# A graph-attention layer with residual and layer norm: the second tile turned by TensorE alone, a re-ordered opening, and from the third tile on each product begun with its flipped half

## The edit

Tile 1 gets no DMA-turned span and four flipped pieces. From tile 2 on, product(t) first multiplies the flipped part of t, then flips t+1, then multiplies the DMA-turned part of t; the flips of tile 1 stand inside and behind product(0). ScalarE now copies out the flipped pieces of tile t right after the exponential and the fp16 copy of the same tile t, and no longer after the exponential of tile t+1; VectorE follows in the same way. The opening is re-ordered: ScalarE sums the squares of five groups of x, VectorE those of three (before three and five), the identity is loaded by the first queue behind W, the transposed magnitudes, the weights of s and the d rows are computed at other places, and the first two tiles' masks, leaky relu, exponential and copies stand at other places between the pairs of h. Semaphores are renamed to suit. The core of the diff (the parts left out are those semaphores and the waits on them, and the buffer that tile 1's fp16 rows lay in, which goes):

```diff
@@ -25,7 +25,7 @@
     KB = F // P
     HG = 4
     NG = NT // HG
-    SA = 3
+    SA = 5
     GC = HG * P
     TP = 2
     NP = NT // TP
...
@@ -43,8 +43,8 @@
-    TURNS = [2 if t < 2 or t >= NT - 3 else 1 for t in range(NT)]
-    FLIPS = [0 if n == 2 else 3 if t % 6 == 5 and t < NT - 6 else 2 for t, n in enumerate(TURNS)]
+    TURNS = [2 if t < 1 or t >= NT - 3 else 0 if t == 1 else 1 for t in range(NT)]
+    FLIPS = [(4, 3 if t % 6 == 5 and t < NT - 6 else 2, 0)[n] for t, n in enumerate(TURNS)]
     WIDE = [N - n * FC if n else DC for n in FLIPS]
...
@@ -228,6 +226,7 @@
         @block.sync
         def _(sp):
             sp.dma_start(w_sb[:], W.rearrange("(b p) k -> p b k", p=P)).then_inc(w_in, 16)
+            sp.dma_start(ident[:], identity).then_inc(ident_in, 16)
             for g in range(NG):
                 ts = slice(g * HG, (g + 1) * HG)
                 sp.dma_start(x_sb[:, ts, :], x_v[:, ts, :]).then_inc(x_in[g], 16)
...
@@ -280,10 +276,8 @@
             load(3)
             for t in range(NT):
                 turn_hi(t)
-                if t == 1:
-                    load(NS)
                 turn_lo(t)
-                if 1 <= t < NT - NS:
+                if t < NT - NS:
                     load(t + NS)
                 if t >= 5:
                     store(t - 5)
...
@@ -365,24 +358,29 @@
             def squares(g):
                 act.wait_ge(x_in[g], 16)
-                nc.scalar.activation(sq_act[:, g], x_sb[:, g * HG:(g + 1) * HG, :], ACT.Square,
+                if g >= 4:
+                    act.wait_ge(xsq_act_done, g - 3)
+                nc.scalar.activation(sq_act[:, g % 4], x_sb[:, g * HG:(g + 1) * HG, :], ACT.Square,
                                      accum_out=xsq[:, g:g + 1]).then_inc(xsq_act_done, 1)
             squares(0)
             act.wait_ge(wT_ready, 1)
             nc.scalar.copy(wT[:, :, 0:F], pre[1][:, 0:KB * F].rearrange("p (b f) -> p b f", b=KB)
                            ).then_inc(wT_copied, 1)
-            nc.scalar.copy(wT[:, :, F], tp[2][:, 0:KB]).then_inc(wT_copied, 1)
             for g in range(NG):
                 act.wait_ge(xT_ready, g + 1)
                 part, u = xT(g * HG)
                 nc.scalar.copy(part[:, u:u + HG, :, :],
                                tp[g % RC].rearrange("p (u b n) -> p u b n", b=KB, n=P)).then_inc(xT_copied, 1)
+                if g == 1:
+                    act.wait_ge(s_weights_ready, 1)
+                    nc.scalar.copy(wT[:, :, F], pre[0][:, 0:KB]).then_inc(wT_copied, 1)
                 if 1 <= g < SA:
                     squares(g)
                 if g >= 2:
                     d_row_group(g - 2)
             d_row_group(NG - 2)
+            d_row_group(NG - 1)
             def top(t):
                 r = t % 2
...
@@ -433,14 +429,11 @@
                     act.wait_ge(v_done, NT)
                 nc.scalar.copy(hi_rows(t, k)[:, 0:WIDE[t]], e32[:, t % NS, k * DC:k * DC + WIDE[t]]).then_inc(hi_done, 1)
-            def high_flipped(t):
+            def high_flipped(t, pieces):
                 r = t % NE
                 if t >= NE:
                     act.wait_ge(prod_done, t - NE + 1)
-                elif t == 2:
-                    act.wait_ge(thi2_in[1], 16)
-                    act.wait_ge(tlo_in[1], turned_to(1))
-                for u in range(FLIPS[t]):
+                for u in pieces:
                     k = flips_to(t - 1) + u
                     at = WIDE[t] + u * FC
                     act.wait_ge(flip_done, k + 1)
...
@@ -460,35 +453,38 @@
                 hs = hp[HB[g]].rearrange("p (t f) -> p t f", t=TP)[:, :, 0:F]
                 nc.scalar.activation(h_hi[:, g * TP:(g + 1) * TP, :], hs, ACT.Copy, scale=sigma[:, 0:1]
                                      ).then_inc(hhi_done, 1)
-                if g == 0:
-                    d_row_group(NG - 1)
-                elif g == 6:
+                if g == 4:
                     top(0)
                     prelu(0)
                     exp_bias(0)
-                elif g == 8:
+                elif g == 7:
                     expo(0)
-                elif g == 10:
+                elif g == 9:
                     high(0, 0)
-                elif g == 11:
+                elif g == 12:
                     high(0, 1)
-            top(1)
-            prelu(1)
-            exp_bias(1)
+                elif g == 13:
+                    top(1)
+                    prelu(1)
+                    exp_bias(1)
             expo(1)
-            high(1, 0)
-            high(1, 1)
-            for t in range(2, NT):
+            high_flipped(1, range(3))
+            top(2)
+            prelu(2)
+            high_flipped(1, range(3, 4))
+            exp_bias(2)
+            expo(2)
+            high(2, 0)
+            high_flipped(2, range(2))
+            for t in range(3, NT):
                 top(t)
                 prelu(t)
+                scaled(t - 3)
                 exp_bias(t)
-                if t >= 3:
-                    scaled(t - 3)
                 expo(t)
-                if t >= 3:
-                    high_flipped(t - 1)
                 for k in range(TURNS[t]):
                     high(t, k)
+                high_flipped(t, range(FLIPS[t]))
         @block.vector
         def _(dve):
...
@@ -642,6 +638,8 @@
             nc.vector.tensor_copy(sigma[:], pre[0][:, 0:1]).then_inc(sigma_ready, 1)
             penalty_half(0, 0)
+            penalty_half(0, 1)
+            masked_nd_piece(0, 0)
             dve.wait_ge(sigma_ready, 1)
             for g in range(NP):
                 dve.wait_ge(hhi_done, g + 1)
...
@@ -650,35 +648,37 @@
                     out=h_lo[:, g * TP:(g + 1) * TP, :],
                     in0=hp[HB[g]].rearrange("p (t f) -> p t f", t=TP)[:, :, 0:F], scalar=sigma[:, 0:1],
                     in1=h_hi[:, g * TP:(g + 1) * TP, :], op0=ALU.mult, op1=ALU.subtract).then_inc(hlo_done, 1)
-                if g == 0:
-                    penalty_half(0, 1)
-                elif g < 3:
-                    masked_nd_piece(0, 2 * g - 2)
-                    masked_nd_piece(0, 2 * g - 1)
-                elif g == 3:
+                if g < 3:
+                    masked_nd_piece(0, g + 1)
+                if g == 2:
                     masked_nd_min(0)
-                elif 5 <= g < 7:
-                    penalty_half(1, g - 5)
-                elif 7 <= g < 11:
-                    masked_nd_piece(1, g - 7)
-                elif g == 11:
+                elif g == 4:
+                    penalty_half(1, 0)
+                    penalty_half(1, 1)
+                    masked_nd_piece(1, 0)
+                elif g == 6:
+                    masked_nd_piece(1, 1)
+                    masked_nd_piece(1, 2)
+                elif g == 9:
+                    masked_nd_piece(1, 3)
                     masked_nd_min(1)
+                    low(0, 0)
                 elif g == 12:
-                    low(0, 0)
-            low(0, 1)
-            penalty(2)
+                    low(0, 1)
+                elif g == 13:
+                    penalty(2)
             masked_nd(2)
-            low(1, 0)
-            low(1, 1)
+            low_flipped(1, range(3))
             penalty(3)
+            low_flipped(1, range(3, 4))
             masked_nd(3)
             for t in range(3, NT + 1):
                 for k in range(TURNS[t - 1]):
                     low(t - 1, k)
+                low_flipped(t - 1, range(FLIPS[t - 1]))
                 if t + 1 < NT:
                     penalty(t + 1)
                     masked_nd(t + 1)
-                low_flipped(t - 1)
                 if t >= 4:
                     moments(t - 4)
             for t in range(NT - NL, NT):
...
@@ -726,10 +719,32 @@
                         last = nc.tensor.transpose(tp[g % RC][:, (u * KB + b) * P:(u * KB + b + 1) * P],
                                                    x_sb[:, g * HG + u, b * P:(b + 1) * P], ident[:])
                 last.then_inc(xT_ready, 1)
-                if g == 2:
+                if g == 1:
+                    pe.wait_ge(a1_in, 16)
                     pe.wait_ge(w2_copied, 1)
+                    for b in range(KB):
+                        for fb in range(KB):
+                            last = nc.tensor.matmul(pre[0][:, b:b + 1], w_sb[:, fb, b * P:(b + 1) * P],
+                                                    a12[:, fb, 0:1], start=(fb == 0), stop=(fb == KB - 1))
+                    last.then_inc(s_weights_ready, 1)
+                elif g == 2:
+                    pe.wait_ge(wT_copied, 2)
+                elif g == NG - 1:
+                    pe.wait_ge(top_step, 1)
                 if g >= 2:
                     d_row_group(g - 2)
+                if g == NG - 2:
+                    pe.wait_ge(wmag_ready, 1)
+                    pe.wait_ge(xroot_ready, 1)
+                    pe.wait_ge(drow_copied, NG - 4)
+                    for m in range(2):
```

(109 more changed lines are left out.)

## What the kernel has to compute

```python
h = x @ W.T
src = h @ a1
dst = h @ a2
e = jax.nn.leaky_relu(src[:, None] + dst[None, :], negative_slope=0.2)
e = jnp.where(adj == 0, jnp.float32(-9e15), e)
attention = jax.nn.softmax(e, axis=1)
x = layernorm(x + attention @ h, axis=-1)
```

## Baseline

| what | us |
|---|---|
| median of 3 runs | 463.94 (462.97 to 464.95) |
| the profiled execution's own time | 466.77 |
| its span in the profile | 464.9 |
| TensorE (PE) busy | 440.6 (95%) |
| VectorE (DVE) busy | 414.9 (89%) |
| ScalarE (ACT) busy | 398.7 (86%) |
| GpSimd (POOL) busy | 284.7 (61%) |

### Its profile

How to read it: one execution, slowest core, us unless ns; L and a number is a source line. 1 busy time by engine, 2 the same in 40 slices (tenths; PEclk the granted TensorE clock), 3 DMA queues, 4 the chain that set the end, 5 groups by cost and what they waited for, 6 DMA issues and landing times. The chain is left out here.

```text
span 464.9 us, 9278 instructions
## 1 busy us (share of the span) xinstructions
PE 440.6 (95%) x3780; PEld 394.7 (85%) x3780; DVE 414.9 (89%) x426; ACT 398.7 (86%) x325; POOL 284.7 (61%) x163
## 2 busy tenths in 40 slices
PE   5999878599999999999999999999999999999995
PEld 5878667379998999999999999999999999998885
DVE  4979899969999999989999989999998999999433
ACT  2948899959899899989899989899998999999900
POOL 0000048627968888747765646777756978889632
PEclk9999998879999999999999999999999999999999
DMA  8991569999989999989999999999999999989991
GB/s 246 402 424 65 100 112 281 277 280 259 299 252 272 279 286 275 285 216 246 251 265 247 279 310 258 287 282 273 278 282 259 265 285 298 273 188 201 198 197 64
DMA packets 164779, 117.34 MB, mean 252 GB/s; under 512 B 147968, under 2 KB 160640, under 8 KB 160640
## 3 DMA queue, kind: packets, MB, share of 16 engines
q1 hardware_dynamic: 164048, 116.67, 97.9%
q10 hardware_dynamic: 688, 0.07, 0.1%
HBM read 75.83 MB, written 4.19 MB: 172 GB/s over the span
## 5 line engine op out<-in xcount | busy, mean ns | idle before, releaser
L337 POOL TENSOR_SCALAR o_sb<-y,mv,rstd 128x256 f32<-128x256 f32 x29 | 98.2, 3385 | 62.7 <-DMA out_dram<-o_sb 62.2
L328 POOL TENSOR_TENSOR rstd<-veps,powers 128x1 f32<-128x1 f32 x32 | 112.7, 3522 | 36.7 <-DVE veps L599 36.7
L552 DVE CUSTOM_DVE_ANT_0 e<-mask,nd_row 128x4096 f32<-128x4096 bf16 x30 | 133.3, 4444 | 1.0
L798 PE MATMUL ps<-h_hi,eT 128*128 128x256 f16 x560 | 128.3, 278 | 6.2 <-DMA eT<-rows 3.4
L799 PE MATMUL ps<-h_lo,eT 128*128 128x256 f16 x560 | 128.3, 278 | 0.0
L811 PE MATMUL ps<-h_lo,eT 128*128 128x256 f16 x464 | 126.5, 273 | 0.0
L810 PE MATMUL ps<-h_hi,eT 128*128 128x256 f16 x464 | 126.5, 273 | 0.0
L812 PE MATMUL ps<-h_hi,eT 128*128 128x256 f16 x464 | 126.5, 273 | 0.0
L416 ACT ACTIVATE e<-e,ebias 128x4096 f32<-128x4096 f32 x32 | 118.8, 3713 | 0.2
L408 ACT ACTIVATE e<-e,s_col 128x4096 f32<-128x4096 f32 x32 | 118.6, 3708 | 0.0
L588 DVE TENSOR_TENSOR eT<-ps,eT 128x1024 f16<-128x1024 f32 x58 | 68.1, 1218 | 14.4 <-ACT eT L447 14.3
(11 more groups left out here) (78 smaller groups left out, 450.5 us busy)
## 6 DMA issues: line engine op xcount, KB each, us to landing
e<-in_adj_dram SPq DMA_DIRECT2D x32, 2048.0 KB, 9.0
eT<-in_x_dram SPq DMA_DIRECT2D x8, 512.0 KB, 8.8
xr<-in_x_dram SPq DMA_DIRECT2D x32, 128.0 KB, 8.5
out_dram<-o_sb SPq DMA_DIRECT2D x32, 128.0 KB, 8.4
eT<-rows SPq DMA_TRANSPOSE x64, 6.1
w_sb<-in_L_gnn_W_dram SPq DMA_DIRECT2D x1, 256.0 KB, 3.6
ident<-in_identity_dram ACTq DMA_DIRECT2D x1, 64.0 KB, 6.8
eT<-eT SPq DMA_TRANSPOSE x4, 4.7
```

What stands on the lines that cost most here:

```text
L328: nc.gpsimd.tensor_tensor(rstd[:, r:r + 1], veps[:, r:r + 1], powers[:, 1:2], ALU.pow).then_inc(rstd_done, 1)
L337: nc.gpsimd.tensor_scalar(o_sb[:, t % 2, :], y[:, r, :], mv[:, r, 0:1], rstd[:, r:r + 1], ALU.subtract, ALU.mult).then_inc(norm_done, 1)
L552: nc.vector.tensor_tensor_reduce(out=e32[:, t % NS, :], in0=mask[:], in1=nd_row[:], scale=1.0, scalar=3e38, op0=ALU.add, op1=ALU.min, accu ...
L798: nc.tensor.matmul(sums, hiT[:, j, :], h_hi[:, j, :], start=(j == 0), stop=False)
```

## A guess before measuring

TensorE bounds the kernel from 100 us on and starves before. 463.9 - 17.5 (idle, low clock) - 2 (shorter opening) + 3.5 (transposes) + 6 (four tiles) + 4 (end) = 457.9 us; predicted 458, range 450 to 465 us.

## Timing with the edit

Run time went up by 4.0%.

The changed kernel takes 482.35 us (median of 4 runs, 481.35 to 482.99) against 463.55 us for the kernel before (4 runs): 1.040 times as long, 95% interval 1.037 to 1.043. It is slower by 18.8 us. Its profiled execution took 482.17 us, with a span of 480.4 us against 464.9 us before, so the two profiles explain 15.5 us of it; the profiled execution of before was one of its longer ones (466.77 us).

A forecast was written before the change was run, and what follows sets the result against it.

The forecast's parts named there:

- The opening: Between 50 and 100 us: nearly all of 17.5 us back, 2 us more from the shorter opening, 3.5 us for added transposes.
- The ring between ScalarE and TensorE: From a tile's last flip to the next's first: ScalarE needs about 9.3 us, TensorE covers it with 96 matmuls, 10.4 us.
- The tiles behind three pieces: Behind each of four tiles with three flipped pieces, TensorE has 72 matmuls, 7.8 us, and stalls about 1.5 us; 6 us together.
- The end: At the kernel's end, ScalarE's lead is about a tile smaller; the three tiles turned by DMA alone may cost 4 us.
- The strongest way to a slower kernel: Tighter coupling stalls TensorE 1 us on some 26 tiles: 480 us, about 467 at half; chance of slower 0.15.

## Review

### Why the prediction was wrong

**The opening: right in kind, some 4 us too large.** The forecast was that nearly all of 17.5 us of idle time and low clock between 50 and 100 us would come back, and 2 us more, less 3.5 us for 32 further TensorE transposes, so 16 us net. In the profile the third product ended 14.0 us earlier, and with the new opening alone (the old order of work put back) the kernel took 452.3 us against 464.6 us, 12.2 us less; the profile of before was of one of its longer executions, so 12.2 is the better figure. The path there was as forecast: TensorE fills with the flips of tile 1 the time in which it waited for that tile's transposes by DMA. But between 50 and 100 us it still idles 2.8 us of the 12.55, where nearly all was counted as won.

**The ring between ScalarE and TensorE: the step that failed.** The prediction said that from the last flip of a tile to the first flip of the next ScalarE needs 9.3 us, which TensorE covers "with half a product twice". That looked at one wait only, that of the flips for the exponential. It left out a second one that comes earlier on the same ring, and so put plain tiles at nothing: product(t) can't start before ScalarE has taken the sums of t-2 out of PSUM, as there are two accumulators, and in ScalarE's list that stands behind the copies of tile t's flipped pieces and the leaky relu of t+1. From the last flip this takes the last copy, a small activation, the leaky relu and the taking out, 1.0 + 0.2 + 3.6 + 0.5 us or 5.3 us by ScalarE's timeline; with the hand-over from engine to engine 5.5 us pass from the first multiply behind the flips (223.31 us for tile 13) to the first of the next product (228.82). In the new order TensorE has only the turned half of t-1 to put against it, 48 matmuls of 0.109 us, 5.2 us; it misses by 0.3 us on each plain tile (12.51 us where it was 12.23). Behind a tile with three flipped pieces the turned half is 24 matmuls, 2.6 us, and 3.0 us lie between two products where there was 0.1, 2.9 us lost.

**The main cause of the measured outcome** is this wait for the accumulator. Moving one line, so that ScalarE takes the sums out ahead of the leaky relu and not behind it, brought the changed kernel from 482.35 to 465.69 us, and brought the plain tile back to 12.23 us. The kernel before has the same wait, but it never ended last there, because ScalarE was far ahead: in products 3 to 28 an accumulator had been free for 9.8 us or more when the product that needed it began, and the exponential of a tile ended 18.6 us or more before its product, as copying flipped pieces after the exponential of the next tile let ScalarE run on. In the new order the accumulator becomes free 0.05 us ahead of its product and the exponential of a plain tile ends 8.7 us ahead, tile after tile, as ScalarE may not go on until TensorE has flipped.

**The tiles behind three pieces: the right tiles, by another wait.** Forecast were 1.5 us for each of four tiles, 6 us together, from the wait for the exponential. The changed kernel lost 16.2 us there, and by the wait for the accumulator. With that taken away the forecast wait came to light, four times, 5.9 us in all and 1.5 at the longest, so that term was sound for a kernel without the other wait, and hidden in this one. With two pieces in every tile the kernel took 462.6 us, 19.8 us less, of which 3.5 us are fewer transposes.

**The clock made it larger.** Three of the four standstills were followed by a lower granted clock. Two stretches of the changed kernel, behind tile 5 and behind tile 11, in the windows view (us, busy and instructions of PE, PEld, DVE, ACT, POOL, granted clock, DMA share, GB/s):

```profile
134.00:137.00 3.00, 0.76 (x4) 0.58 (x5) 2.96 (x2) 2.92 (x4) 0.74 (x1) 0.80 0.94 382
137.00:140.00 3.00, 3.00 (x20) 2.25 (x19) 3.00 (x1) 3.00 (x2) 3.00 (x1) 0.63 0.85 338
...
214.00:217.00 3.00, 0.69 (x7) 0.63 (x8) 2.96 (x2) 2.92 (x4) 0.67 (x1) 1.00 1.12 364
217.00:220.00 3.00, 3.00 (x30) 2.70 (x28) 3.00 (x1) 3.00 (x1) 3.00 (x1) 1.00 0.93 373
```

The gap between the two products is 3.0 us in both. After the first the granted clock is 0.63 over 3 us and 20 matmuls get done, after the second it is 1.00 and 30 get done. Tile 6 took 16.58 us and tile 12 took 15.13, so stretches at 1.2 GHz, the lower of the clock's two levels, added 1.4 us there; tiles 18 and 24 (16.80 and 16.56 us) have 1.7 and 1.4. So of the 22.7 us lost in products 3 to 28, 6.5 us fell on plain tiles, 11.6 us are the four standstills themselves and 4.6 us the clock behind three of them. The prediction had no term for the first or the last.

**The end: right in kind, 1.7 us too small.** Forecast were 4 us because ScalarE's lead is smaller when the three tiles turned by DMA alone begin; measured were 5.7 us over these three products. Here it is not the accumulator, which was free 1.5 us before product 29 began: TensorE stands still for 3.0 us ahead of product 29 in the changed kernel and for the same 3.0 us where the sums are taken out earlier, and its long waits in this stretch are for turned halves (2.7 us for one of them). The lead is indeed smaller, the exponential of tile 29 ends 9.5 us before its product and ended 17.0 before; that this is the cause was not tried by itself. With the sums taken out earlier the three products still took 6.5 us more than before, so mending the first wait does not mend the end. That is why that kernel only draws level: the opening gives 14.9 us to the end of product 2, the exponential's wait takes 6.8 (3 to 28), the end 6.5, and 1.2 go behind the last product.

**The strongest way to a slower kernel**, about 1 us of stall on some 26 tiles and 467 to 480 us in all, named the right place, the coupling, but not the shape: 22 tiles lose 0.3 us and four lose 2.9 to 4.6 us each. Forecast were 458 us in a range of 450 to 465. Of the 24.4 us that are missing, 16.7 lie in products 3 to 28 (22.7 measured, 6 forecast), 2.0 in the opening and 2.9 at the end; 3.3 more come in as the medians differ by 18.8 us and the two profiles by 15.5, and 0.4 goes off as the sum started from 463.9 and not from 463.55.

### What to carry to other kernels

When the order of work on one engine is changed, go round the whole ring with the other engine and write down every wait on it, with the work that each side has to put against it. A buffer that is given back late (here an accumulator whose emptying stands behind a 3.7 us activation) counts as much as data that comes late, and the wait that one thinks of first may be hidden by another. Take the shortest tile for it: 5.5 against 5.2 us costs 0.3 us, 5.5 against 2.6 us costs 2.9 us each time.

Put instructions that give a buffer back ahead of long ones in an in-order list, as soon as their input is sure to be ready; that was 16.7 us for one moved line. And when a change has two parts that can stand alone, measure each: here the opening alone was worth 12.2 us and the order alone cost 24.2 (one execution), so only the opening was worth keeping.

### What the runs showed of the hardware

In the changed kernel, standstills of TensorE of the same length, 3.0 us, at the same place of the program did not all have the same effect: behind three of the four the granted clock fell, behind one it stayed at 1.00. With the new order in the kernel before it was the other way round: tile 12 took 16.89 us, with a granted clock of 0.50 from 226 to 229 us, and the three others 15.23 us, which makes 1.7 us for the fall. In the steady state at the full clock the step from one 256-column matmul to the next is 0.109 us here (12.23 us for the 96 multiplies and 16 transposes of a plain tile). The Trainium skill, page "TensorE: Matmul & The Clock Gate", section "Wait — 56ns, not 53.3ns?", has the columns over 2.4 GHz and 2.5 ns more, which for 256 columns is an estimate of 0.109 us; the trace agrees.

VectorE's masking instruction (4096 columns, L548) lasted 4.42 us in some tiles and 4.85 in others, from the same code. Which it was went with GpSimd's small addition (L317), which takes 0.73 us undisturbed. Two neighbouring tiles' instructions of VectorE, and then the GpSimd ones that belong to them, from the timeline of the changed kernel:

```profile
187.93 4.85 DVE L548 CUSTOM_DVE_ANT_0 e<-mask,nd_row 128x4096 f32<-128x4096 bf16 x1
...
200.89 4.42 DVE L548 CUSTOM_DVE_ANT_0 e<-mask,nd_row 128x4096 f32<-128x4096 bf16 x1
```

```profile
187.77 0.73 POOL L317 TENSOR_TENSOR y<-y,xr 128x256 f32<-128x256 f32 x1 [3.22 <-ACT y L447]
...
201.20 4.70 POOL L317 TENSOR_TENSOR y<-y,xr 128x256 f32<-128x256 f32 x1 [4.38 <-ACT y L447]
```

Where GpSimd's addition began about 0.15 us before VectorE's instruction, as in the first pair, it kept its 0.73 us and VectorE took 4.85; where it began 0.3 to 0.5 us after it, as in the second, VectorE took 4.42 and the addition 4.5 to 4.7 us, until some 0.6 us behind VectorE's end. The Trainium skill, page "SBUF — State Buffer", section "SBUF: two separate sides", calls the port pair that the two share an exclusive lock, held by whichever starts first for its whole instruction, where VectorE's instruction has two SBUF inputs and GpSimd's reads SBUF; the trace agrees in both directions. It is not what set the time: with two pieces in every tile VectorE lasted the longer time in 26 of 30 cases, against 16 of 30 in the changed kernel, and that kernel was 19.8 us faster; in both, every product from 3 to 28 began within 0.06 us behind ScalarE's taking out of the sums.
